# Last products on 128 rows without fillers, memsets on GpSimd, scale folded into the weights, and slots set anew

## What was changed

The diff does six things. The low-rank products that add the maxima for entries 14 and 15 take 128 rows of `pick` and `late_shift`, with zeros behind the first 8, in place of 8 rows; ScalarE writes the zeros. No filler products are issued. Three of the four memsets of `ks` go to GpSimd behind the first power, over all 128 partitions, and the fourth stands later on VectorE; the low part of the router's weights moves behind the first shift. The normalisation of the first block's second entry is done by VectorE. The feed-forward's column scale is multiplied once into its weights, and ScalarE squares and sums the product and copies it to `fo`, where VectorE did both from scaled values. Slots of the scan, the attention, the weight split, the transfers and the queue order on GpSimd are set anew.

```diff
     return dict(top=(at, at + 1, at + 3, at + 3), keep=at + 5, take=at + 5, own=at + 7, keep_exp=at + 5,
-                take_exp=at + 7, clamp=at + 9, own_exp=at + 9, den=at + 9, take_v=at + 10, now_v=at + 11,
-                num=at + 12, y_sum=at + 14, den_sum=at + 15, inverse=(at + 15, at + 17, at + 18, at + 19), y=at + 20,
-                y_turn=at + 22)
+                take_exp=at + 7, clamp=at + 9, own_exp=at + 9, den=at + 9, take_v=at + 9, now_v=at + 10, num=at + 12,
+                y_sum=at + 14, den_sum=at + 15, inverse=(at + 15, at + 17, at + 18, at + 18), y=at + 19,
+                y_turn=at + 21)
...
-WKV_PLAN = wkv_plan(0, (12, 24), (12, 25), 48, (59, 63), 65, 69, 74)
-WKV_FIRST = wkv_plan(0, (8, 12), (13, 16), 39, (46, 47), 50, 55, 59)
+WKV_PLAN = wkv_plan(0, (9, 24), (12, 25), 48, (59, 63), 66, 69, 74)
+WKV_FIRST = wkv_plan(0, (9, 11), (13, 16), 39, (48, 50), 52, 56, 60)
...
-ATTN_SLOTS = (83, 99, 158, 174, 194, 210, 234, 250, 267, 291, 308, 327, 348, 359, 382, 393)
+ATTN_SLOTS = (83, 99, 158, 174, 194, 210, 234, 250, 268, 291, 308, 327, 348, 359, 382, 393)
 FIRST_LATE, FIRST_LAST = STARTS[-2], STARTS[-1]
...
-PLAN = plan_of(8, 2.0, 1, 5, 1.5, 4, 4, 1, 4, 11, 9)
+PLAN = plan_of(8, 2.0, 1, 5, 1.5, 4, 4, 1, 4, 11, 11)
 LATE_PLAN = plan_of(8, 1.5, 1, 8, 1.5, 4, 2, 1, 5, 7, 8)
-LAST_PLAN = plan_of(11, 1.0, 1, 2, 1.25, 3, 2, 6, 7, 6, 18)
+LAST_PLAN = plan_of(11, 1.0, 1, 2, 1.25, 3, 2, 6, 8, 5, 15)
 PLAN_END = 6
-K_LOAD, K_HIGH, K_LOW, K_OUT, K_IN = -23, -12, -11, -8, -2
+K_LOAD, K_HIGH, K_LOW, K_OUT, K_IN = -22, -12, -11, -7, -4
 SHIFT_UNIT = 512.0
 STAGES = 7
-SPLIT_SLOTS = (-21, -20, -19, -17, -16, -15, -10, -5, -3, 1, 10, 14, 15, 16, 19, 25, 29, 34, 38, 41, 43, 45, 50, 51, 54)
+LOAD_LAG = 4
+SPLIT_SLOTS = (-27, -24, -21, -19, -18, -17, -12, -9, -4, -2, 7, 11, 12, 13, 17, 25, 35, 37, 40, 43, 46, 48, 49, 50, 56)
 CLEAR_SLOTS = (61, 66, 71, 76)
-FILL, FILL_SLOT = 2, SLOTS * BLOCKS + 3 * LAG + 2
+FILL, FILL_SLOT = 0, SLOTS * BLOCKS + 3 * LAG + 2
 PICK_SLOT = 79
...
-MOE_FIRST = dict(pe=(0, 1, 2), dve=(1, 2), act=(0,), pool=(0, 1))
-X_LEAD = 23
+MOE_FIRST = dict(pe=(0, 1, 2), dve=(1, 2), act=(0, 1, 2), pool=(0, 2))
+X_LEAD = 12
...
     return [(n, slot - wkv_start(n)) for n in range(BLOCKS) if 0 <= slot - wkv_start(n) <= wkv_plan_of(n)["route"] + 1]
+
+
+def xn_turns(n, turns):
+
+    return 2 * STARTS[n] + turns * SIZES[n] - (turns if n == 0 else 2)
...
         vb = [arena[:, (8 + i) * FEAT:(9 + i) * FEAT].rearrange("p (h t) -> p h t", h=HALF) for i in range(2)]
-        pick = arena[0:HEADS, 0:2 * FEAT].bitcast(F16).rearrange("k (h t) -> k h t", h=HEADS)
-        late_shift = [arena[0:HEADS, 2 * FEAT + i * P:2 * FEAT + (i + 1) * P].bitcast(F16) for i in range(BATCH - FIRST_LAST)]
+        pick = arena[:, 0:2 * FEAT].bitcast(F16).rearrange("k (h t) -> k h t", h=HEADS)
+        late_shift = [arena[:, 2 * FEAT + i * P:2 * FEAT + (i + 1) * P].bitcast(F16) for i in range(BATCH - FIRST_LAST)]
         eye_sb = sb("eye_sb", [P, P])
...
         nmean_ready = sem("nmean_ready")
+        xn_early = sem("xn_early")
+        ks_set = sem("ks_set")
         xn_ready = sem("xn_ready")
...
         square_ready = sem("square_ready")
+        ffn_scaled = sem("ffn_scaled")
         norm_ready = sem("norm_ready")
...
         N_CONSTS = 2
-        N_SET = 19
+        N_SET = 15
...
             def load(n):
+                if n >= 1:
+                    sp.wait_ge(stats_ready, 2 * STARTS[n - 1] + SIZES[n - 1])
                 sp.dma_start(res[n], x[STARTS[n]:STARTS[n] + SIZES[n]].rearrange("b t c -> t b c")).then_inc(x_in, 16)
...
                 early = range(STAGES) if slot == FIRST_SLOT else ()
-                for j in (*early, *(j + STAGES for j in split_tiles(slot) if j + STAGES < TILES)):
+                for j in (*early, *(j + STAGES for j in split_tiles(slot - LOAD_LAG) if j + STAGES < TILES)):
                     if j >= STAGES:
...
                         sp.wait_ge(score_written, score_no[("exp", m - QK, 7)])
+                    else:
+                        sp.wait_ge(ks_set, QK)
                     for row, part, head in ((0, 0, 0), (16, 0, 0), (32, 0, 4), (48, 0, 4), (64, 1, 0), (80, 1, 4)):
...
                         norm_scale(var_ready, 2 * n + k + 1, rstd[:, 0:nb], ve[:, 0:nb], nb, rstd_ready)
+                        if n == 0 and k == 0:
+                            for i in range(QK - 1):
+                                nc.gpsimd.memset(ks[i][:, :, :], SHIFT_UNIT).then_inc(ks_set, 1)
                 for h in range(HALF):
...
                     act.wait_ge(w_lo_ready, TILES)
-                    nc.scalar.activation(pick, eye_sb[0:HEADS, 0:HEADS].unsqueeze(2).to_broadcast([HEADS, HEADS, P]), ACT.Copy,
+                    nc.scalar.activation(pick, eye_sb[:, 0:HEADS].unsqueeze(2).to_broadcast([P, HEADS, P]), ACT.Copy,
                                          scale=SHIFT_UNIT).then_inc(pick_set, 1)
+                    nc.scalar.activation(arena[:, 2 * FEAT:3 * FEAT], eye_sb[:, 0:1].to_broadcast([P, FEAT]), ACT.Copy,
+                                         scale=0.0).then_inc(pick_set, 1)
...
                         act.wait_ge(shift_out, 16 * m)
-                    dst = shift[:, :] if m < FIRST_LAST else late_shift[m - FIRST_LAST]
+                    if m == FIRST_LAST:
+                        act.wait_ge(pick_set, 2)
+                    dst = shift[:, :] if m < FIRST_LAST else late_shift[m - FIRST_LAST][0:HEADS, :]
                     nc.scalar.activation(dst, misc_ps[0:HEADS, 0:FEAT], ACT.Copy, scale=-1.0 / SHIFT_UNIT).then_inc(misc_read, 1)
...
                     act.wait_ge(nmean4_ready, m + 1)
-                    if m >= 1:
-                        act.wait_ge(square_ready, m)
                     nc.scalar.activation(x4n[:, :], xb, ACT.Identity, bias=nmean4[:, :], scale=rstd4[:, :]).then_inc(x4_ready, 1)
...
                                          ACT.Copy).then_inc(misc_read, 1)
+                if a == plan["ffn"]:
+                    act.wait_ge(misc_written, misc_no[("ffn", m)])
+                    if m >= 1:
+                        act.wait_ge(res_ready, m)
+                    nc.scalar.activation(fo[:, :], misc_ps[:, 0:FEAT], ACT.Square, accum_out=sc[:, 0:1]).then_inc(square_ready, 1)
+                    act.wait_ge(square_ready, m + 1)
+                    nc.scalar.activation(fo[:, :], misc_ps[:, 0:FEAT], ACT.Copy).then_inc(misc_read, 1)
                 if a == plan["ffn"] + 3:
...
                 for k in range(2):
-                    for b in range(nb):
+                    for b in range(nb if n else 1):
                         if w == plan["norm"][k]["scaled"][b]:
...
                     shift_mean(rstd4_ready, m + 1, [nmean4[:, :]], [mv4[:, 0:1]], [rstd4[:, :]], nmean4_ready)
-                if a == plan["ffn"]:
-                    dve.wait_ge(misc_written, misc_no[("ffn", m)])
-                    if m == 0:
-                        dve.wait_ge(consts_in, 16 * N_CONSTS)
-                    else:
-                        dve.wait_ge(res_ready, m)
-                    nc.vector.tensor_tensor(fo[:, :], misc_ps[:, 0:FEAT], ffn_s[:, :], ALU.mult).then_inc(misc_read, 1)
-                    dve.wait_ge(misc_read, misc_no[("ffn", m)])
-                    nc.vector.tensor_tensor_reduce(x4n[:, :], fo[:, :], fo[:, :], 1.0, 0.0, ALU.mult, ALU.add,
-                                                   sc[:, 0:1]).then_inc(square_ready, 1)
+                if m == 0 and a == plan["x4_turn"]:
+                    dve.wait_ge(consts_in, 16 * N_CONSTS)
+                    for h in range(HALF):
+                        nc.vector.tensor_tensor(ffn_sb[:, h, :], ffn_sb[:, h, :], ffn_s[:, :], ALU.mult).then_inc(ffn_scaled, 1)
                 if a == plan["ffn"] + 2:
...
                     link(nc.vector.tensor_scalar(sc[:, 9:10], sc[:, 8:9], sc[:, 6:7], MAX_NORM, ALU.mult, ALU.mult))
+                    dve.wait_ge(misc_read, misc_no[("ffn", m)])
                     nc.vector.scalar_tensor_tensor(xb, fo[:, :], sc[:, 9:10], xb, ALU.mult, ALU.add).then_inc(res_ready, 1)
...
                                    [rstd[:, b:b + 1] for b in range(nb)], nmean_ready)
+                        if n == 0:
+                            dve.wait_ge(nmean_ready, k + 1)
+                            nc.vector.tensor_scalar(xn[:, 1, :], res[0][:, 1, :], rstd[:, 1:2], nmean[:, 1:2], ALU.mult,
+                                                    ALU.add).then_inc(xn_early, 1)
+                        if n == 0 and k == 1:
+                            nc.vector.memset(ks[QK - 1][STACK:P, :, :], SHIFT_UNIT).then_inc(ks_set, 1)
+                        if n == 0 and k == 0:
+                            dve.wait_ge(gate_w_hi, 1)
+                            nc.vector.scalar_tensor_tensor(gw_lo[:, :, :], gw[:, :, :], W_SCALE, gw_hi[:, :, :], ALU.mult,
+                                                           ALU.subtract).then_inc(gate_w_lo, 1)
```

(19 more changed lines are left out.)

## What the kernel has to compute

```python
x = x + wkv(w, u, layernorm(x), ctx)          # recurrent scan over positions, one state for each channel
h = layernorm(x)                              # 16 experts, inner size 176, top 6, and one shared expert of 352
x = x + sum_e combine[:, e] * (silu(h @ w1_e.T) * (h @ w3_e.T)) @ w2_e.T + shared(h)
q = layernorm(x)                              # 8 heads of 16 positions each; attention runs over the 256 features
attn = softmax(einsum('bct,bcs->bts', q / 2, ctx / 2))        # 1 / sqrt(16) in all, split over both
x = x + einsum('bts,bcs->bct', attn, ctx)     # ctx is key and value
out = (layernorm(x) @ weight) * scale         # scale: one factor for each of 256 columns
n = max(norm(out), 1e-7); out = out * tanh(n) / (n + 1e-7)
out = out * min(0.99 / max(norm(out), 1e-7), 1)
x = x + out
```

## Where the time went without the edit

| | before |
|---|---|
| time, median of 3 runs (lowest, highest) | 695.33 us (694.85, 695.83) |
| profiled execution: own time, span | 700.4 us, 698.6 us |
| busy PE, DVE, ACT, POOL (share of the span) | 594.8 (85%), 529.6 (76%), 400.7 (57%), 431.5 (62%) us |
| granted TensorE clock, mean of the span | 0.952 |
| 200 to 300 us: PE, DVE, ACT, POOL busy | 97.69, 79.15, 50.30, 50.85 us of 100 |
| 645 to 660 us: PE, DVE, ACT, POOL busy; clock | 14.07, 10.43, 9.24, 4.92 us of 15; 0.74 |
| 660 to 680 us: PE, DVE, ACT, POOL busy; clock | 19.86, 7.42, 11.36, 6.32 us of 20; 0.50 |
| 680 to 699 us: PE, DVE, ACT, POOL busy; clock | 13.46, 8.61, 3.60, 3.18 us of 19; 0.77 |

### Its profile

The page is one execution under the profiler, slowest core; times in us unless marked ns, Lnnn a source line. Parts: engine busy times, 40 slices in busy tenths (PEclk is TensorE's granted clock), DMA queues, the critical chain, the costliest instruction groups (busy, mean ns, idle before and its releaser), DMA issues.

```text
span 698.6 us, 14859 instructions
## 1 busy us (share of the span) xinstructions
PE 594.8 (85%) x5160; PEld 394.0 (56%) x5160; DVE 529.6 (76%) x1203; ACT 400.7 (57%) x795; POOL 431.5 (62%) x461
## 2 busy tenths in 40 slices
PE   0166668999899999998999999899998987868997
PEld 0055456655456666555565666566666866745545
DVE  7765897769997588899869688988677776755634
ACT  3667565454547434455565584555673876677651
POOL 3667797547767334778556576576574876767331
PEclk9998889999999999999999999999999999998657
DMA  6644313141114015231511241312112333212000
GB/s 215 191 112 151 100 37 114 45 137 57 61 44 134 31 50 137 73 95 39 137 51 39 60 130 44 108 51 92 57 44 70 86 87 76 68 44 75 14 8 16
DMA packets 61371, 55.58 MB, mean 80 GB/s; under 512 B 8512, under 2 KB 49472, under 8 KB 61296
## 3 DMA queue, kind: packets, MB, share of 16 engines
q1 hardware_dynamic: 61296, 54.63, 27.1%
HBM read 48.11 MB, written 6.48 MB: 78 GB/s over the span
## 4 chain that ended last, share of the span: by engine, by line
PE 49%; DVE 23%; issue 11%; POOL 9%; ACT 5%; DMA 2%; SPq 1%; POOLq 0%; DVEq 0%; ACTq 0%
PE gate_ps L1132 12%; PE up_ps L1132 9%; PE av_ps L1238 4%; PE y_ps L1153 3%; PE y_ps L1154 3%; PE y_ps L1155 3%; PE score_ps L1212 3%; DVE mx L919 3%; POOL pr_lo L641 3%; DVE gate_ps L871 3%; PE score_ps L1192 2%; POOL w_lo L612 2%; DVE hb L890 2%; POOL h_lo L606 2%; DVE th L878 2%
## 5 line engine op out<-in xcount | busy, mean ns | idle before, releaser
L606 POOL TENSOR_TENSOR h_lo<-hb,h_hi 128x512 f16<-128x512 f32 (+1 forms) x125 | 124.6, 998 | 83.1 <-ACT h_hi L714 82.9
L641 POOL TENSOR_TENSOR pr_lo<-pr,pr_hi 128x512 f16<-128x512 f32 x120 | 140.5, 1178 | 35.8 <-ACT pr_hi L761 35.4
L706 ACT ACTIVATE th<-gate_ps 128x512 f32<-128x512 f32 (+1 forms) x125 | 63.4, 507 | 122.9 <-PE gate_ps L1132 114.1
L1153 PE MATMUL y_ps<-w_hi,h_hi 128*128 128x256 f16 x400 | 109.9, 275 | 5.3 <-POOL h_lo L606 5.3
L1155 PE MATMUL y_ps<-w_hi,h_lo 128*128 128x256 f16 x400 | 109.8, 275 | 0.0
L1154 PE MATMUL y_ps<-w_lo,h_hi 128*128 128x256 f16 x400 | 109.8, 274 | 0.0
L1132 PE MATMUL gate_ps<-xT_hi,w_hi 128*128 128x512 f16 (+1 forms) x250 | 86.3, 345 | 21.2 <-DVE th L878 20.9
L756 ACT ACTIVATE pr<-score_ps 128x512 f32<-128x512 f32 x128 | 75.3, 588 | 37.9 <-PE score_ps L1212 23.7
L919 DVE TENSOR_REDUCE mx<-score_ps 128x2 f32<-128x512 f32 x112 | 76.9, 686 | 25.8 <-PE score_ps L1192 24.9
L871 DVE SCALAR_TENSOR_TENSOR gate_ps<-th,gate_ps 128x512 f32<-128x512 f32 (+1 forms) x110 | 63.7, 579 | 37.0 <-ACT th L706 36.7
L1132 PE MATMUL up_ps<-xT_hi,w_hi 128*128 128x512 f16 (+1 forms) x250 | 86.3, 345 | 4.0 <-DVE hb L890 3.7
(11 more groups left out here) (177 smaller groups left out, 1348.3 us busy)
## 6 DMA issues: line engine op xcount, KB each, us to landing
cb<-c_scratch SPq DMA_DIRECT2D x24, 256.0 KB, 3.4
qz<-experts SPq DMA_DIRECT2D x13, 384.0 KB, 3.4
arena<-experts SPq DMA_DIRECT2D x12, 384.0 KB, 3.5
cb<-c_scratch SPq DMA_DIRECT2D x28, 128.0 KB, 3.2
ks<-k_scratch SPq DMA_DIRECT2D x96, 32.0 KB, 2.1
qz<-q_scratch SPq DMA_DIRECT2D x96, 32.0 KB, 1.9
cb<-c_scratch SPq DMA_DIRECT2D x12, 224.0 KB, 3.1
cb<-c_scratch SPq DMA_DIRECT2D x12, 192.0 KB, 2.7
```

Of the source, the lines that this page charges most:

```text
L606: nc.gpsimd.tensor_tensor(h_lo[t % (LAG + 1)][:, 0:tok], hb[t % 2][:, 0:tok], h_hi[t % (LAG + 1)][:, 0:tok], ALU.subtract).then_inc(h_lo_r ...
L641: nc.gpsimd.tensor_tensor(pr_lo[(8 * m + e) % 3][:, :], pr[e % 2][:, :], pr_hi[e % 4][:, :], ALU.subtract).then_inc(pr_lo_ready, 1)
L1153: nc.tensor.matmul(dst, rows_hi, w_hi[:, 2, j, :], start=(j == 0 and b % 2 == 0), stop=False, skip_group_check=True)
```

## Measured

New time over old: 0.9895, so faster.

The changed kernel takes 688.12 us (median of 4 runs, 686.26 to 688.92), the kernel before in the same session 695.09 us (694.73 to 695.83): ratio 0.9895, 95% interval 0.9873 to 0.9917, so 7.0 us are gone. The profiled execution of the changed kernel is itself one of the four (688.92 us, span 687.0), while that of the kernel before was 5 us above its median; the two spans therefore differ by 11.6 us, more than the kernels do. In later sessions the kernel before spread more widely, and its granted clock went with its time: 691.80 us at a mean of 0.980, 695.97 at 0.968, 699.91 at 0.950. At 0.952, the profiled execution of the kernel before is thus one of those with a low clock, and what its trace shows of the tail does not hold for all of them.

What follows compares the result with a forecast made beforehand. After the last expert tile TensorE was taken to set the order, with ScalarE the next limit. Gains of 9 + 2.5 + 0.5 + 1.5 = 13.5 us off 695.3, less about 1 us, gave 683 us, range 676 to 691.

Steps and rivals of the forecast that it cites:

- The fillers cost TensorE's queue 9 us in the stretch of exponentials, and leaving them out frees this even at the lower clock.: Tail after the last expert tile: 38 fillers queue some 8 us ahead of useful products; removal counted as 9 us.
- 128 rows cost what 8 rows cost, since the columns are the same.: Maxima products of the last two entries: 128 rows cost what 7.6 us for 26 shows; no gain counted.
- 3 us in the serial end.: Serial end: 2.5 us from the transposition no longer behind fillers, 0.5 us from fillers and vector product leaving later links.
- 1.5 us in the head, part of it swallowed.: Head: memsets and one normalisation leave the path, the input transfer decides; 1.5 us gained, part perhaps swallowed by weight splitting.
- 1 us lost to the squares and copies on ScalarE.: Between the experts' activations: ScalarE takes on squares and copies, which costs about 1 us of the gain.
- The named way to a slower time: ScalarE waits for the feed-forward product before the next expert tile, 14 entries at 1 us each; slower had chance 0.04.
- The slots.: Crowded middle: a poorer order of slots, together with ScalarE's waits, would make the time 697 us; slower had chance 0.04.

## Afterwards

### Why the prediction was right on the time and wrong on its causes

The forecast was 683 us with a range of 676 to 691, the time is 688.1: the direction holds, and a little over half of the forecast gain came, 7.0 us. It came from other parts than those that carried the sum, so that it fell into the range is in good part luck. The main cause of the measured gain is the move of the feed-forward's scale and squares out of VectorE's queue, together with the slots set for it. With only the 128 rows put in and the fillers left out, the kernel before takes 694.4 us; the whole change takes 688.1, so 6.2 us come from the rest, and the scan's earlier start gives 0.45 of them. With the move alone undone the changed kernel takes 693.4 us (5.3 more), with the old slots alone 691.4 (3.3 more). Together that is more than 6.2: the two hang together, and neither was tried alone in the kernel before. The 128 rows help too (691.2 us on 8 rows, 3.0 more), and the removal of the fillers works against them (684.1 us with fillers back, 4.1 less, of which the traces show 2.6 behind the last expert sum).

The four undoings add up to 5.3 + 3.3 + 3.0 - 4.1 = 7.5 us. That this lies near 7.0 shows nothing, since the terms overlap and the 7.0 hangs on the kernel before: its clock in the tail is high in some executions and low in others, and against its medians of the later sessions, 694.4 to 699.3 us, the gain would be 6.3 to 11.2 us.

Point by point:

- *The fillers cost TensorE's queue 9 us in the stretch of exponentials, and leaving them out frees this even at the lower clock.* This is the step that failed: far too large beside 8 rows, wrong in sign beside 128. Left out of the kernel before alone, where the clock stayed at its lower level as the step has it, they gave a ratio of 0.9968 (0.9936 to 1.0), some 2 us in place of 9. Beside 128 rows leaving them out cost time: 694.4 us without and 690.4 with them in the kernel before, 688.1 and 684.1 in the changed one. The step's own figure was read low, too: ahead of 683 us the fillers take 11.7 us in the profiled execution, not 8. The fillers' 19.7 us were read as time to be had; but without them TensorE was about as busy and the clock at 0.50, and beside 128-row products the fillers went with a clock of 1.00.
- *128 rows cost what 8 rows cost, since the columns are the same.* This priced the edit at nothing, and it is worth 3.0 us in the changed kernel and some 8 in the kernel before, where the time became 690.4 us (ratio 0.9888, 0.9824 to 0.9952). The columns are the same; the level of the clock in which they run is not: 0.50 from 655 to 685 us in the profiled execution with 8 rows, 1.00 with 128 and fillers. The kernel before had that low clock in some of its executions only; at a mean clock of 0.980 it took 691.8 us.
- *3 us in the serial end.* 0.2 came: from the last attention result to the end 13.04 us before and 12.81 after. The transposition is nearer by 1.5 us, but without fillers the clock falls to 0.50 there and the feed-forward product takes 2.08 us. With fillers back the product takes 1.13 us and this end 10.57.
- *1.5 us in the head, part of it swallowed.* The scan began 0.45 us earlier. Missing from the sum was that GpSimd's memsets hold VectorE's normalisation (2.42 us; 0.41 with the memsets ahead of the input). With that moved, the kernel takes 686.0 us, 2.1 less than the changed kernel, and the scan begins 1.88 us earlier, so by these figures the weight split swallows none of it.
- *1 us lost to the squares and copies on ScalarE.* Wrong in sign: undone, the move costs 5.3 us under the new slots. The operations were weighed by their length on ScalarE; not weighed was that VectorE stood still for the product in front of other entries' work (7.4 us of waits from 640 us on with the squares there, none without), beside the two operations of 0.42 and 0.62 us on average for each entry that it sheds. How the 5.3 us divide between wait and work was not separated; most of them arise before 640 us, where the stretch from the first block's last expert sum to the fifth's takes 490.9 us with the squares on VectorE and 484.8 without. The named way to a slower time, ScalarE waiting for the feed-forward product, happens (6.5 us from 640 us on), and the kernel is faster all the same.
- *The slots.* They were given no term and no price but as a risk; undone, they cost 3.3 us. They do not help everywhere: between the last expert sums of the first and third block the changed kernel's trace is 1.9 us longer than that of the kernel before, and 4.9 shorter from the third to the fifth. The change also sets ScalarE's queue order anew, not GpSimd's alone (`act=(0,)` becomes `act=(0, 1, 2)`), and no run undoes that by itself. With GpSimd's old order the kernel takes 688.1 us, as with the new one.

On the clock, the Trainium skill's page "TensorE: Matmul & The Clock Gate" (section "What's actually happening") says that sustained activity takes the array from 1.2 to 2.4 GHz. The profiled execution of the kernel before does not fit this as far as the profile's busy time goes: TensorE was busy 29.86 of 30 us, fillers of 128 rows included, and stayed at a granted 0.50. What the chip counts was not tried. The runs show that with 128 rows in place of 8 the mean clock was higher without fillers (0.944 to 0.957 against 0.933 to 0.940 in the kernel before, 0.954 to 0.959 against 0.934 to 0.944 in the changed one), and that beside fillers it stayed at 0.972 to 0.984 in all eight executions with 128 rows, where the kernel before ranged from 0.949 to 0.980. How much each single slot does was not tried either.

### What to carry to other kernels

An operation that waits for a product blocks all that stands behind it in its engine's queue; when choosing its engine, price the work that stands behind it, not only the length of the operation. A part undone alone is priced under everything else that the change brought: the move and the slots cost 8.6 us undone one by one, and there were 6.2 to lose. A low granted clock on a busy TensorE is something to explain before its filler products are called waste: ask which products run there, on how many rows, and test rows and fillers separately. Such a kernel can also take its time at one clock in one execution and at the other in the next, so look at the clock of each before two times are compared. When an operation is moved to GpSimd, look at what VectorE does at that moment.

### What the runs showed of the hardware

- In one execution TensorE stayed at 1.2 GHz for 30 us at 29.86 us busy, with products on 8 rows between full ones; with 128 rows (and zeros in 120 of them) and the same order it was at 2.4 GHz in the same stretch, 24.71 us busy of 30. Other executions of the kernel with 8 rows had a mean clock of up to 0.980, near the 0.977 to 0.984 with 128 rows.
- Three memsets on GpSimd of 2.73 us in all held a VectorE operation of 0.41 us (one SBUF input, 32-bit, both scalars per partition) for 2.0 us. The Trainium skill's page "SBUF — State Buffer" (section "Who interferes with whom") says that such an operation can contend with GpSimd for a shared port pair, which whoever issues first holds for its whole instruction. The trace agrees that one engine blocks; it adds that the operation, which started at 6.00 us, was not done in the breaks between the memsets and ended at 8.42, after the last of them (8.27).
